# Moving half of the early shared feed-forward blocks from the router tiles into the attention heads

**Trace summary.** The page is one execution under the profiler, slowest core; times in us unless marked ns, Lnnn a source line. Parts: engine busy times, 40 slices in busy tenths (PEclk is TensorE's granted clock), DMA queues, the critical chain, the costliest instruction groups (busy, mean ns, idle before and its releaser), DMA issues.

```text
span 427.7 us, 6628 instructions
## 1 busy us (share of the span) xinstructions
PE 341.1 (80%) x1786; PEld 261.5 (61%) x1786; DVE 240.4 (56%) x822; ACT 123.9 (29%) x361; POOL 301.3 (70%) x379
## 2 busy tenths in 40 slices
PE   0978686587777499949999999999999999999100
PEld 0867586576676365427776767877666687876000
DVE  5997969979989876813333343433333333343044
ACT  1243012122313359722232333223233222323000
POOL 9699899797586035675778788776887788877410
PEclk9999989989969679959999999999999999999655
DMA  8999950000000000025999999999999995555679
GB/s 274 392 385 368 344 180 22 6 29 15 13 14 21 20 28 28 26 65 132 228 251 259 268 240 260 251 232 250 238 242 249 230 240 130 82 88 72 86 224 339
DMA packets 42323, 72.93 MB, mean 170 GB/s; under 512 B 4912, under 2 KB 31024, under 8 KB 42160
## 3 DMA queue, kind: packets, MB, share of 16 engines
q1 hardware_dynamic: 30000, 55.21, 39.2%
q0 software_dynamic: 12288, 17.31, 22.8%
HBM read 55.19 MB, written 17.31 MB: 169 GB/s over the span
## 4 chain that ended last, share of the span: by engine, by line
PE 47%; DMA 13%; POOL 6%; issue 4%; DVE 3%; ACT 0%; SPq 0%; DVEq 0%; POOLq 0%; ACTq 0%
PE bank L1172 14%; PE bank L1061 9%; DMA routed_sum<-prod,slot_token 8%; PE bank L1191 5%; PE bank L1193 5%; PE bank L1079 5%; DMA qT<-token_rows,slot_token 3%; PE bank L1157 3%; POOL kv L378 2%; DMA kT<-routed_sum 2%; POOL routed_sum L475 1%; PE bank L1181 1%; PE bank L1182 1%; POOL qT L462 1%; DVE prod L528 1%
## 5 line engine op out<-in xcount | busy, mean ns | idle before, releaser
L475 POOL DMA_INDIRECT routed_sum<-prod,slot_token x64 | 101.4, 1585 | 35.9 <-DVE gate L740 10.0
L1172 PE MATMUL bank<-w_sb,xn 128*128 128x352 f32 x256 | 88.4, 469 | 0.3 <-ACT xn L924 0.3
L462 POOL DMA_INDIRECT qT<-token_rows,slot_token x64 | 67.9, 1060 | 20.2 <-issue 14.6
L378 POOL TENSOR_TENSOR kv<-kT 128x256 f32<-128x256 f32 (+1 forms) x128 | 63.4, 525 | 7.8 <-PE bank L985 7.8
L1172 PEld LDWEIGHTS bank<-w_sb,xn 128*128 128x128 f32 x256 | 49.5, 194 | 28.8 <-issue 13.2
L749 DVE TENSOR_TENSOR he<-ge,bank 128x176 f32<-128x176 f32 x64 | 21.6, 337 | 76.3 <-ACT ge L932 76.3
L983 PE MATMUL bank<-kv,T 128*128 128x192 f32 x128 | 38.0, 382 | 28.9 <-DVE prod L528 25.8
L932 ACT ACTIVATE ge<-bank 128x176 f32<-128x176 f32 x64 | 20.3, 317 | 133.3 <-PE bank L1172 133.3
L760 DVE TENSOR_SCALAR prod<-bank,gate 128x256 f32<-128x256 f32 x64 | 30.9, 484 | 49.5 <-PE bank L1193 33.3
L528 DVE TENSOR_TENSOR prod<-bank,qT 128x128 f32<-128x128 f32 (+1 forms) x192 | 51.2, 322 | 6.6 <-POOL o L399 3.5
L1061 PE MATMUL bank<-kT,sw_sb 128*128 128x512 f32 (+1 forms) x96 | 49.6, 622 | 0.0
(11 more groups left out here) (110 smaller groups left out, 558.0 us busy)
## 6 DMA issues: line engine op xcount, KB each, us to landing
w_sb<-in_wa SPq DMA_DIRECT2D x64, 480.0 KB, 5.0
routed_sum<-blank SPq DMA_DIRECT2D x2, 2176.0 KB, 19.4
wb_sb<-in_wb SPq DMA_DIRECT2D x64, 48.0 KB, 5.1
token_rows<-rows SPq DMA_DIRECT2D x16, 136.0 KB, 1.7
T<-in_taps SPq DMA_DIRECT2D x4, 512.0 KB, 7.2
T<-routed_sum SPq DMA_DIRECT2D x4, 512.0 KB, 5.3
kT<-routed_sum SPq DMA_DIRECT2D x4, 512.0 KB, 5.6
out<-kT SPq DMA_DIRECT2D x4, 512.0 KB, 4.2
```

Of the source, the lines that this page charges most:

```text
L378: last = pool.tensor_tensor(kv[:, h % KVR, :, part].rearrange("p a (i j) -> p a i j", i=HH2), ki.unsqueeze(3).to_broadcast([P, LB * GB, HH ...
L462: pool.indirect_dma_start(out=xe[:, s, :], out_offset=None, in_=xf_dram, in_offset=bass.IndirectOffsetOnAxis(ap=slot_token[:, e:e + 1], ax ...
L475: pool.indirect_dma_start(out=acc_dram[i], out_offset=bass.IndirectOffsetOnAxis(ap=slot_token[:, e:e + 1], axis=0), in_=ye[:, j % YE_R, :] ...
L1172: last = pe.matmul(HH[j % 2][:, 0:2 * FI], lhsT=xeT[:, j % 2, k, :], rhs=w_sb[:, r, k * 2 * FI:(k + 1) * 2 * FI], start=k == 0, stop=k == 1)
```

**Timings so far.**

- time, median of 3 runs: 427.46 us (426.33 to 428.78)
- time of the profiled execution: 429.51 us
- its span: 427.7 us
- TensorE busy: 341.1 us (80%)
- VectorE busy: 240.4 us (56%)
- ScalarE busy: 123.9 us (29%)
- GpSimd busy: 301.3 us (70%)
- DMA, mean over the span: 170 GB/s
- mean granted TensorE clock: 0.922 of full speed

**Task.**

```python
kv = einsum('bhil,bhjl->bijhl', k, v)                    # k = v = ctx, 16 heads of 8
y = irfft(rfft(kv) * rfft(ssm_kernel))[..., :L] + kv * D # causal convolution over 256
x = x + einsum('bijhl,bhil->bjhl', y, layernorm(x))      # attention output, reshaped
xf = layernorm(x)
scores = softmax(xf @ gate_w.T)                          # 64 experts
gate_vals, idx = top_k(scores, 6)
# each expert takes its first 128 tokens in order: gather, then
h = silu(xe @ w1.T) * (xe @ w3.T)
routed = scatter-add of gate_vals * (h @ w2.T)
z = (silu(xf @ sw1.T) * (xf @ sw3.T)) @ sw2.T            # shared, 352 hidden columns
out = x + routed + z
```

**Modification.** The first three early blocks go into the attention heads: their twelve single matmul pairs over one k-part ("quarters") follow the convolutions of heads 8 to 15 of group 2 and 6 to 9 of group 3, ScalarE's part follows its stages for tiles 4, 5, 7 and 8, and GpSimd's part comes after heads 3, 7 and 15 of group 3. The other three blocks stay in the tail, a half (gate or up) at each of the tiles u = 9 to 14, at the end of the tile's TensorE work. Scratch and the first block group's result now lie in the part of the weight ring that belongs to experts 11 to 15, whose loads wait until two additions of the shared result are done. ScalarE's `early` is split in two, and bank waits are added.

```diff
--- before.py
+++ after.py
@@ -55,6 +55,8 @@
 FM = 3
 FN = GB * P
 EARLY = 6
+IN_HEADS = 3
+FIRST_LOADS = 11
 SPREAD = 56
 
 
@@ -137,13 +139,12 @@
         xe = qT[:, :, :, :].rearrange("p g a c -> p (g a c)")[:, 0:XR * ROW].rearrange("p (r c) -> p r c", c=ROW)
         ye = prod[:, :, :, :].rearrange("p r a c -> p r (a c)")[:, :, 0:L]
 
-        qT_rest = qT[:, :, :, :].rearrange("p g a c -> p (g a c)")[:, XR * ROW:XR * ROW + 3 * FN].rearrange(
-            "p (r c) -> p r c", c=FN)
-        prod_rows = prod[:, 0:3, :, :].rearrange("p r a c -> p r (a c)")
-        SG = (qT_rest, prod_rows)
+        w_flat = w_sb[:, :, :].rearrange("p r c -> p (r c)")[:, FIRST_LOADS * WA:]
+        SG = [w_flat[:, i * 3 * FN:(i + 1) * 3 * FN].rearrange("p (r c) -> p r c", c=FN) for i in range(2)]
         T_flat = T[:, :, :].rearrange("p h l -> p (h l)")
-        HS = [T_flat[:, i * FM * FN:(i + 1) * FM * FN].rearrange("p (m c) -> p m c", c=FN) for i in range(2)] + [
-            kv[:, :, :, :].rearrange("p r a c -> p (r a c)").rearrange("p (m c) -> p m c", c=FN)]
+        HS = [area.rearrange("p (m c) -> p m c", c=FN) for area in (
+            w_flat[:, 6 * FN:6 * FN + FM * FN], T_flat[:, 0:FM * FN],
+            kv[:, :, :, :].rearrange("p r a c -> p (r a c)"), T_flat[:, FM * FN:2 * FM * FN])]
         SILU = T_flat[:, 2 * FM * FN:].rearrange("p (r c) -> p r c", c=FN)
 
         A0 = kT[:, :, :, :].rearrange("p g a c -> p (g a c)").rearrange("p (t d) -> p t d", d=L)
@@ -216,6 +217,10 @@
 
 
         NORM = H + 8
+
+        UNITS = [(u, n, k) for n in range(IN_HEADS) for u in ("g", "u") for k in range(2)]
+        EARLY_PE = dict(zip([(2, h) for h in range(8, 16)] + [(3, h) for h in range(6, 10)], UNITS))
+        EARLY_POOL = [(3, 3), (3, 7), (3, 15)]
         LEFT = (H * GROUPS - NORM) // (H // GB) - 1
         LEAD = 2
         POOL_LEAD = 5
@@ -227,7 +232,7 @@
 
         def hs_of(n):
 
-            return HS[n // FM % 3], n % FM
+            return HS[n // FM], n % FM
 
         def pieces(e):
 
@@ -293,9 +298,8 @@
                 sp.dma_start(wb_sb[0:FR, r, :], wb[e, :, :]).then_inc(wb_in[j], 16)
 
             sp.wait_ge(s_wb_zero, 1)
-            for b in range(2):
-                for j in range(BLK):
-                    load_weights(b, j)
+            for e in range(FIRST_LOADS):
+                load_weights(*divmod(e, BLK))
 
 
             with sp.Fori(0, GROUPS) as g:
@@ -307,6 +311,9 @@
                     sp.dma_start(xf_dram[bass.ds(t * P, P), :], rows[:, j, :]).then_inc(stored[j], 16)
 
 
+            sp.wait_ge(z_added, GB // 2)
+            for e in range(FIRST_LOADS, 2 * BLK):
+                load_weights(*divmod(e, BLK))
             for b in range(2, E // BLK):
                 for j in range(BLK):
                     sp.wait_ge(e_down, (b - 2) * BLK + j + 1)
@@ -428,6 +435,8 @@
                 for h in range(H):
                     products(g, h, True)
                     sum_i(H * g + h - SUM_LAG)
+                    if (g, h) in EARLY_POOL:
+                        early(EARLY_POOL.index((g, h)))
                     if h >= POOL_LEAD:
                         between(g, h - POOL_LEAD)
                     elif not (isinstance(g, int) and g == 1):
@@ -450,7 +459,7 @@
                 sum_i(H * GROUPS + n)
 
             scale2(GROUPS - 1)
-            for n in range(EARLY):
+            for n in range(IN_HEADS, EARLY):
                 early(n)
 
             def fetch(b, j):
@@ -849,14 +858,16 @@
                     act.wait_ge(hs_early, n - 1)
                 else:
                     act.wait_ge(s_const, 7)
-                    act.wait_ge(red_done, sums(H * GROUPS, False))
-                    act.wait_ge(pool_red_done, sums(H * GROUPS, True))
                 act.activation(th, G[0:rows_of, :], ACT.Tanh, scale=0.5).then_inc(th_ready, 1)
                 act.activation(g, G[0:rows_of, :], ACT.Copy).then_inc(g_emptied, 1)
                 act.wait_ge(th_ready, n + 1)
                 act.activation(th, th, ACT.Identity, scale=0.5, bias=half[0:rows_of, 0:1]).then_inc(g_out, 1)
+
+            def early_up(n):
+
+                rows_of = min(P, FS - n % FM * P)
                 act.wait_ge(u_done, n + 1)
-                act.activation(u, U[0:rows_of, :], ACT.Copy).then_inc(u_out, 1)
+                act.activation(SG[n % 2][0:rows_of, 2, :], U[0:rows_of, :], ACT.Copy).then_inc(u_out, 1)
 
             def silu_shared(n):
 
@@ -895,6 +906,10 @@
                 stage_xf(u, u)
                 if u > 0:
                     hot(u - 1)
+                if u in (4, 5, 7):
+                    early((4, 5, 7).index(u))
+                if u in (4, 5, 8):
+                    early_up((4, 5, 8).index(u))
 
             stage_xf(LEFT + 1, LEFT + 1)
             softmax(LEFT)
@@ -911,8 +926,9 @@
                     stage_xf(u + 3, u + 3)
                 if u + 4 < B:
                     norm2((u + 4) // GB, u % GB)
-                if u - LEFT < EARLY:
-                    early(u - LEFT)
+                n, up_part = IN_HEADS + (u - LEFT) // 2, (u - LEFT) % 2
+                if n < EARLY:
+                    (early_up if up_part else early)(n)
             act.activation(silu_table[:, :], token1[0:1, 0:1], ACT.Silu)
 
 
@@ -996,6 +1012,8 @@
                     pe.wait_ge(y_used, H * GROUPS)
                 else:
                     pe.wait_ge(x2_done, GB * g)
+                if g == 2:
+                    pe.wait_ge(u_out, 2)
                 for j in range(GB):
                     for lb in range(LB):
                         last = pe.transpose(ATT[g][j // 2][:, (j % 2) * L + lb * P:(j % 2) * L + (lb + 1) * P],
@@ -1056,6 +1074,11 @@
                 out, col, done = (G, 0, g_done) if unit == "g" else (U, FS, u_done)
                 if k == 0 and n > EARLY:
                     pe.wait_ge(silu_ready if unit == "g" else hs_ready, n - EARLY)
+                elif k == 0 and unit == "g" and n in (0, 2, 3):
+                    pe.wait_ge(x2_done, GB * 2 if n == 0 else GB * 3)
+                    pe.wait_ge(xfT_ready, GB * (n // FM + 1))
+                    if n:
+                        pe.wait_ge(g_emptied, n)
                 elif k == 0 and n > 0:
                     pe.wait_ge(g_emptied if unit == "g" else u_out, n)
                 last = pe.matmul(out[0:rows_of, :], lhsT=sw13_sb[:, k, col + m * P:col + m * P + rows_of],
@@ -1076,7 +1099,7 @@
                         pe.wait_ge(hs_ready, last_block - EARLY + 1)
                 for m in range(FM):
                     rows_of = min(P, FS - m * P)
-                    last = pe.matmul(Z[:, (t % 2) * L:(t % 2 + 1) * L], lhsT=HS[g % 3][0:rows_of, m, j * P:(j + 1) * P],
+                    last = pe.matmul(Z[:, (t % 2) * L:(t % 2 + 1) * L], lhsT=HS[g][0:rows_of, m, j * P:(j + 1) * P],
                                      rhs=sw2_sb[0:rows_of, m, :], start=m == 0, stop=m == FM - 1)
                 last.then_inc(z_done, 1)
 
@@ -1100,6 +1123,8 @@
             def group(g):
                 for h in range(H):
                     conv(g, h)
+                    if (g, h) in EARLY_PE:
+                        gate_or_up(*EARLY_PE[g, h])
                     if isinstance(g, int) and g == 0:
                         if h in (7, 10, 13):
                             transpose_q((h - 4) // 3)
@@ -1130,14 +1155,8 @@
             transpose_o(GROUPS - 1)
             run((stage_router, LEFT + 1), (stage_xf, LEFT + 2))
             for u in range(LEFT, B):
-                n = u - LEFT
-                run((stage_router, u + 2),)
-                if n < EARLY:
-                    if n == 0:
-                        pe.wait_ge(x2_done, GB * (GROUPS - 1))
-                    for k in range(2):
-                        gate_or_up("g", n, k)
-                run((stage_xf, u + 3))
+                n = IN_HEADS + (u - LEFT) // 2
+                run((stage_router, u + 2), (stage_xf, u + 3))
                 if u < B - 1:
                     run((stage_count, u), (stage_rank, u + 1))
                 else:
@@ -1145,7 +1164,7 @@
                     run((stage_table, u - 1), (stage_table, u))
                 if n < EARLY:
                     for k in range(2):
-                        gate_or_up("u", n, k)
+                        gate_or_up("gu"[(u - LEFT) % 2], n, k)
 
 
             def rows_in(b, j):
```

**Effect.** Run time went up by 1.1%.

The changed kernel took 432.64 us in the median of 4 runs (431.52 to 435.52), the kernel before 427.3 us beside it. The ratio is 1.0112, interval 1.0073 to 1.0152. Measured again beside the experiments it was 1.0115 (1.0079 to 1.015). Ratios and their intervals leave out single slow executions (over 1.5% above the fastest of the same kernel), while medians and ranges include them.

What follows compares the result with a forecast made beforehand. The prediction took the router tail's chain to run through always-busy TensorE, then ScalarE's order once units left. It summed 427.5 - 8.5 (tail) + 4.5 (attention) = 423.5 us, range 417.5 to 428.5.

Steps and rivals of the forecast that it cites:

- the delayed loads of experts 11 to 15 should be in time: Expert stage: weights are wanted some 15 us after the wait ends, so the sum took no cost for these loads.
- The saving in the tail: Router tail, 149.8 to 181 us: six of 12 shared feed-forward units leave, saving about 8.5 us; TensorE alone 10.7 us.
- six tiles at 1.2 us: Router tail: a tile falls from 4.8 us to 3.4 to 3.7 us, set by ScalarE's order, against TensorE's 3.0.
- one unit fewer at half clock: Start of the router tail: one cold unit less, 3.52 us at half clock against 1.77 to 1.80 us otherwise.
- The cost in attention: Attention heads: twelve quarters of 0.89 us and GpSimd's early blocks cost 4.5 us in the sum.
- The third group: Attention, second half of this group: a quarter a head makes TensorE just over full, three banks absorb some; about 1.5 us.
- The last group: Attention: quarters cost double at half clock in 120 to 125 us, GpSimd's second block joins its chain; together about 3 us.
- The rival named for a slower kernel: Logits, softmax and router ring holds tail over 4.2 us a tile, saving 4; attention loses 6 to 7: 430 us; slower 0.13.

**Why the prediction was wrong.**

The forecast was 423.5 us, within 417.5 to 428.5 us; the time was 432.64 us, 1.1% over the kernel before (interval 0.7% to 1.5%).

**The main cause is the weight loads.** The change puts scratch where the weights of experts 11 to 15 lie, and lets these loads wait until the first shared results are added. This part alone, put into the kernel before, took 436.78 us against 427.79 us (ratio 1.0205, interval 1.0095 to 1.0314): by the medians more than the whole change lost. The changed kernel did less badly, and its attention and tail together had gained 2.5 us by the first gather (4.8 us in a second pair of traces).

**The step that failed** was "the delayed loads of experts 11 to 15 should be in time", from which the sum took nothing for them. As far as the traces show they were in time: no engine is seen waiting for a weight load. Being in time was the wrong question. The loads were issued together with those that SyncE had to keep behind them, 16 between 209.7 and 228.4 us, and within 210 to 260 us a load then took 10.4 us to land instead of 4.5 us. The same DMA engines carry the scatters, and these took 7.3 us instead of 5.4 us; the experts' gathers took 6.2 us instead of 4.7 us. With the late loads alone it was 11.6 us for a load and 7.4 us for a scatter. Each scatter waits for the one two experts earlier into the same buffer, and VectorE waits for a scatter to free its output. From first gather to end the traces have 252.2 us after and 243.6 us before (248.6 and 245.7 us in second traces). How long VectorE waited for scatters is no measure of the loss: 65.5 and 39.4 us in two traces of the changed kernel, 16.2 and 23.5 us before, and 24.0 us with only the late loads added. With only the late loads added, the chain of waits from 225 to 262 us was 97.6% scatter DMA; before, TensorE alone was in it. That slower scatters carry the loss is read from the traces; no run slowed the scatters alone.

The Trainium skill, "DMA: Bandwidth & Descriptors", section "Queues, rings and completion order", says that each DMA engine takes turns among the queues it has work for, packet by packet. The scatters' longer landing while loads queue (7.3 us against 5.4 us) agrees with that; no run here looked at single packets.

**How the loss divides between burst and number is open**, that is, between loads issued close together and more loads moved in the experts' time. In the kernel before, two late loads with none held behind them cost 3.1 us (ratio 1.0067, interval 1.002 to 1.0113). Holding back the later ring loads, with no load added, gave 433.78 us against 428.26 us, with an interval from 0.9961 to 1.025. In the changed kernel, spreading the loads took the burst away and left 431.2 us; three of them then ran beside the first gather, which took 6.71 us instead of the 3.1 us of other traces. Moved behind that gather they left 430.48 us, against 431.87 us for the changed kernel in the same session, but five loads in a row then went out beside the first scatters, which landed in 7.1 us instead of 4.4 us within 200 to 220 us. So what is shown is that late loads cost the time, not that their being bunched is all of it.

Single traces, from the first gather to the end, fall into three lots. The kernel before took 243.6 and 245.7 us, and with two late loads 244.2 us. The changed kernel with the loads spread took 247.6 us, and with them behind the first gather 247.4 us. Where the loads of experts 16 and on all stood behind the shared additions it was more: 252.2 and 248.6 us in the changed kernel (248.7 and 251.7 us with TensorE's or GpSimd's part in attention cut down), 249.7 us with the late loads alone, and 249.7 us with all sixteen first loads at the start and only those later loads held back. The last figure speaks for the bunching; the timed runs don't prove it.

**The saving in the tail** was forecast as 8.5 us and measured 7.2 us (38.9 to 31.7 us from the last attention transposes to the first gather). Half of the TensorE units and half of ScalarE's part had left the tiles, as forecast. The term was 1.3 us too large. It was six tiles at 1.2 us, which make 7.2 us, and one unit fewer at half clock. This last part did not come, which fits the 7.2 us: the first unit in the tail, which took 3.73 us before, still took 3.30 us, at half clock, and a unit at full clock takes 1.96 us there. TensorE's granted clock was 0.50 in 150 to 160 us and 0.81 in 160 to 165 us, against 0.70 and 1.00 before. VectorE rose to 4.75 of 5 us busy in 165 to 170 us; whether it became a limit there is not shown.

**The cost in attention** was forecast as 4.5 us and measured 4.8 us (2.6 us by the second traces), but by other parts, so that the sum came near it by luck. The third group, where eight quarters stand in eight successive heads, was priced at 1.5 us and lost 5.0 us. With the quarters cut to 8 columns its end came back by 4.65 us, 4.0 us of it within this group. It began at half clock, where the first quarter took 1.25 us instead of 0.86 us, and after that TensorE was busy 5.00 of 5 us. The forecast's own figures give more than it priced: heads of 2.3 us in which TensorE was busy 3.5 to 4.1 of 5 us have 0.4 to 0.7 us free for a quarter of 0.89 us, an estimate of 1.6 to 3.8 us over eight heads.

The last group, priced at 3 us for half-clock quarters and for GpSimd on the chain, lost nothing further. Its quarters ran at full clock: from 120 to 130 us the granted clock was 1.00 after the change. Before it was 0.50 in 120 to 125 us, and with the quarters cut to 8 columns it was 0.51 there again. With GpSimd's blocks cut to 8 columns, attention ended 1.8 us earlier, close to what two executions of the changed kernel differ by (1.4 us).

**The rival named for a slower kernel**, a tail held by the router ring with attention losing 6 to 7 us, did not happen either: the tail saved 7.2 us and attention lost 4.8 us. The slower time came from the stage that the sum had left out.

**What to carry to other kernels.**

When scratch borrows a buffer that was to be prefetched, ask two things of the deferred loads: what else their queue issues in order behind them, and which small DMAs on the critical ring (here, scatters chained through two buffers) share the engines at that time. "The data arrives before it is used" is only half of the test. Moving loads to the next quiet-looking place can hit another DMA on the path, as the first gather was.

**What the runs showed that was not expected.**

- The first gather of token rows landed in 6.71 us instead of 3.1 us when three weight loads of 480 KB were issued within 2 us of it.
- In the last group the quarters came with a full clock. Some 8 to 13 us after the third group's transposes (120 to 125 us before, 125 to 130 us after) the granted clock was 0.50 in both traces of the kernel before and 1.00 in both of the changed one. In the 5 us ahead of that, TensorE had been busy 1.21 us before and 2.07 us after. It is not so in each execution: the changed kernel with its loads kept behind the first gather had 0.66 at that place, and its last group took 34.3 us instead of 32.8 us.
- Single executions of one kernel differ by more than the effects sought: 13 runs of the kernel before went from 425.31 to 434.89 us, and all but the slowest up to 431.20 us. The kernel before with only the later ring loads held back runs the same program until its first held load, yet started its first gather at 180.8 us, where the kernel before's two traces have 184.1 and 185.0 us. Its clock in 150 to 160 us was 1.00, against 0.70:

```profile
150.00:160.00 10.00, 9.24 (x64) 5.23 (x63) 7.53 (x23) 8.56 (x23) 4.19 (x5) 1.00 0.09 30
```

- So the 8.6 us between the first two traces' expert stages are not exact; by the second pair they are 2.9 us (248.6 against 245.7 us), and this second execution of the kernel before took 432.4 us where its median is 428.26 us. The timed medians, not the stages of single traces, carry what is called shown above.
